# Token rows of 512 B instead of 520 B for the expert stage's DRAM buffer

### What is the reference?

```python
# 1: attention over pixels, embedding of 64 channels
f = softmax(theta @ phi / sqrt(64)); x = x + proj_w @ (f applied to x)
# 2: attention over tokens
t = tokens(x)
t = t + softmax((ln(t) Wq + bq)(ln(t) Wk + bk)^T / sqrt(128)) (ln(t) Wv + bv)
# 3: mixture of 8 experts, each token goes to its best two
z = ln(t); top_w, top_i = top_k(z @ Wg + bg, 2); top_w = softmax(top_w)
for e in range(8):
    h = gelu(z @ W1[e] + b1[e])                      # 128 -> 512
    out += w_dense[:, e:e+1] * (h @ W2[e] + b2[e])   # 512 -> 128
t = t + out
```

### What does the change do?

A row of zbuf shrinks from 260 f16 values (520 B) to 256 (512 B). The constant of channel 0 is no longer stored: its place in the high part holds the token's first expert, and its place in the low part the row's target, both as 16-bit integers. A scattered row is values 1 to 256 of ZZ, so a row is 127 high channels, first expert, 127 low channels, target. The constant thus belongs at partition 127 of the transposed tile: zT is preset there once by VectorE, ScalarE copies only partitions 0 to 126, and W1 is loaded with its row 0 (replaced by b1) at partition 127. A whole tile is loaded with rows 2p and 2p+1 in partition p, 1024 contiguous bytes, where it had rows p and p+128.

```diff
-ROW = 2 * P + 4   # stays for ZZ in SBUF
+SENT = 2 * P
-        ZN = ZZ[:, :, 2 * P:ROW].bitcast(I32)
+        first_of, row_of = (ZZ[:, :, k].bitcast(I16) for k in (P, 2 * P))
...
-        zbuf = nc.dram_tensor("zbuf", [E * CAP + E * P, ROW], F16, kind="Internal").ap()
+        zbuf = nc.dram_tensor("zbuf", [E * CAP + E * P, SENT], F16, kind="Internal").ap()
...
-                sp.dma_start(Xw.rearrange("p (e h) -> p e h", e=E), W1.rearrange("e d h -> d e h")).then_inc(w1_in, 16)
+                sp.dma_start(Xw[0:P - 1].rearrange("p (e h) -> p e h", e=E),
+                             W1.rearrange("e d h -> d e h")[1:P]).then_inc(w1_in, 16)
...
-                sp.dma_start(rows_[:, 0:2 * P], zer[:]).then_inc(pad_done, 16)
-                sp.dma_start(rows_[:, 2 * P:ROW], padid[:, e].bitcast(F16)).then_inc(pad_done, 16)
+                sp.dma_start(rows_[:, 0:SENT - 2], pad[:, 0:SENT - 2]).then_inc(pad_done, 16)
+                sp.dma_start(rows_[:, SENT - 2:], pad_row16[:, e, :].bitcast(F16)).then_inc(pad_done, 16)
...
-                    sp.dma_start(tin[:, b], zbuf[ds(r * TR, TR), :].rearrange("(q p) r -> p q r", q=2)) \
+                    sp.dma_start(tin[:, b], zbuf[ds(r * TR, TR), :].rearrange("(p q) r -> p q r", q=2)) \
...
-                        in_=ZZ[:, t, :], in_offset=None).then_inc(scattered[t // T], 16)
+                        in_=ZZ[:, t, 1:1 + SENT], in_offset=None).then_inc(scattered[t // T], 16)
...
-                        for t in W10b:
-                            nc.gpsimd.memset(t[0:1, :], 0.0).then_inc(w1_zeroed, 1)
...
+            for t in W10b:                 # VectorE, before the first unit
+                nc.vector.memset(t[96:P, :], 0.0).then_inc(w1_zeroed, 1)
...
-                cp(zT[:, j % 2, :, r], FT[j % 2].rearrange("p (h r) -> p h r", h=2)[:, :, r]).then_inc(zt_ready, 1)
+                cp(zT[0:P - 1, j % 2, :, r], FT[j % 2].rearrange("p (h r) -> p h r", h=2)[0:P - 1, :, r]) \
+                    .then_inc(zt_ready, 1)
...
+                    for h in range(2):
+                        nc.vector.memset(zT[96:P, :, h, :], (CST, 0.0)[h]).then_inc(zt_preset, 1)
...
-                words = tin[:, j % IN_BUFS, :, 2 * P:ROW].bitcast(I32)
+                first_, row_ = (tin[:, j % IN_BUFS, :, k].bitcast(I16) for k in (P - 1, SENT - 1))
```

More of the change, by code:

```diff
@@ L24 @@
 I32 = mybir.dt.int32
+I16 = mybir.dt.int16
 U32 = mybir.dt.uint32
@@ L106, in build @@
         nvec = sb("nvec", [P, 1], F32)
-        svec = sb("svec", [P, 2], F32)
+        svec = sb("svec", [P, 1], F32)
         rec = sb("rec", [P, 1], F32)
@@ L147, in build @@
         spare = sb("spare", [P, 1], F32)
+        svec1 = sb("svec1", [P, 1], F32)
         WT = sb("WT", [P, 2, TT], F32)
-        padid = sb("padid", [P, PADS, 2], I32)
-        zer = sb("zer", [P, 2 * P], F16)
+        token_row = sb("token_row", [P, TT], I32)
+        pad_row = sb("pad_row", [P, PADS], I32)
+        pad_row16 = sb("pad_row16", [P, PADS, 2], I16)
+        pad = sb("pad", [P, SENT], F16)
         EH0, EH1 = (EH[:, j].rearrange("p a b -> p (a b)") for j in range(2))
@@ L185, in build @@
         Xg = Xw.rearrange("p (g d) -> p g d", g=E * HC)
-        tin = EH0[:, 0:IN_BUFS * 2 * ROW].rearrange("p (b q r) -> p b q r", q=2, r=ROW)
-        zT = EH0[:, IN_BUFS * 2 * ROW:IN_BUFS * 2 * ROW + 4 * TR].rearrange("p (b h r) -> p b h r", b=2, h=2)
+        tin = EH0[:, 0:IN_BUFS * 2 * SENT].rearrange("p (b q r) -> p b q r", q=2, r=SENT)
+        zT = EH0[:, IN_BUFS * 2 * SENT:IN_BUFS * 2 * SENT + 4 * TR].rearrange("p (b h r) -> p b h r", b=2, h=2)
         hh, hl = (EH1[:, at:at + 2 * HC * TR].rearrange("p (b r) -> p b r", b=2)
@@ L282, in build @@
         zt_ready = sem("zt_ready")
+        zt_preset = sem("zt_preset")
         h_full = sem("h_full")
@@ L447, in expert_first_rows @@
             def expert_first_rows():
+                sp.wait_ge(w1_zeroed, 2)
                 for e in range(E):
-                    sp.dma_start(W10b[e // PAIRS][:, e % PAIRS * HID:(e % PAIRS + 1) * HID],
-                                 W1[e, 0, :].partition_broadcast(P)).then_inc(w1_row_in, 16)
+                    sp.dma_start(W10b[e // PAIRS][0:P - 1, e % PAIRS * HID:(e % PAIRS + 1) * HID],
+                                 W1[e, 0, :].partition_broadcast(P - 1)).then_inc(w1_row_in, 16)
             def unused_tiles():
-                sp.wait_ge(iotas, 7)
+                sp.wait_ge(iotas, 9)
                 unused = zbuf[E * CAP:, :].rearrange("(n p) r -> n p r", p=P)
                 for n in range(E):
-                    sp.dma_start(unused[n, :, 0:2 * P], zer[:]).then_inc(pad_static, 16)
-                    sp.dma_start(unused[n, :, 2 * P:ROW], padid[:, E + n].bitcast(F16)).then_inc(pad_static, 16)
+                    sp.dma_start(unused[n, :, 0:SENT - 2], pad[:, 0:SENT - 2]).then_inc(pad_static, 16)
+                    sp.dma_start(unused[n, :, SENT - 2:], pad_row16[:, E + n, :].bitcast(F16)) \
+                        .then_inc(pad_static, 16)
             for m in range(UNITS):
@@ L477, in _, with pad_after @@
                     sp.wait_ge(w1_in, 16)
-                    sp.dma_start(Xw[0:1], b1).then_inc(w1_in, 16)
-            def pad(e):
+                    sp.dma_start(Xw[P - 1:P], b1).then_inc(w1_in, 16)
+            def pad_after(e):
                 r = sp.value_load(padrow[0:1, e:e + 1], min_val=e * CAP, max_val=e * CAP + TT * P)
                 rows_ = zbuf[ds(r, P), :]
-                sp.dma_start(rows_[:, 0:2 * P], zer[:]).then_inc(pad_done, 16)
-                sp.dma_start(rows_[:, 2 * P:ROW], padid[:, e].bitcast(F16)).then_inc(pad_done, 16)
+                sp.dma_start(rows_[:, 0:SENT - 2], pad[:, 0:SENT - 2]).then_inc(pad_done, 16)
+                sp.dma_start(rows_[:, SENT - 2:], pad_row16[:, e, :].bitcast(F16)).then_inc(pad_done, 16)
             def load_tile(j):
@@ L533, in _ @@
                 load_tile(j)
-                pad(j - FIRST)
+                pad_after(j - FIRST)
             sp.wait_ge(pad_done, 16 * 2 * E)
@@ L564, in _ @@
             iot = nc.gpsimd.iota
[L565 to L569, removed]
+            iot(token_row[:], [[2 * P, TT]], base=0, channel_multiplier=2).then_inc(iotas, 1)
+            iot(pad_row[:], [[P, PADS]], base=2 * TT * P - 1, channel_multiplier=1).then_inc(iotas, 1)
+            nc.gpsimd.memset(pad[:], 0.0).then_inc(iotas, 1)
+            nc.gpsimd.memset(svec1[:], WS).then_inc(iotas, 1)
+            pool.wait_ge(iotas, 4)
+            nc.gpsimd.affine_select(out=svec1[:], in_=svec1[:], compare_op=ALU.not_equal, fill=WS / CST, base=1 - P,
+                                    pattern=[[0, 1]], channel_multiplier=1).then_inc(iotas, 1)
+            nc.gpsimd.memset(pad[:, P - 1:P].bitcast(I16), 2 * E).then_inc(iotas, 1)
+            nc.gpsimd.tensor_copy(pad_row16[:, :, 1], pad_row[:]).then_inc(iotas, 1)
+            nc.gpsimd.tensor_copy(row_of, token_row[:]).then_inc(iotas, 1)
+            nc.gpsimd.memset(pad_row16[:, :, 0], 0).then_inc(iotas, 1)
             kw = dict(channel_multiplier=0, allow_small_or_imprecise_dtypes=True)
@@ L582, in _ @@
             pool.wait_ge(tri_zero, 1)
-            pool.wait_ge(iotas, 13)
+            pool.wait_ge(iotas, 18)
             nc.gpsimd.affine_select(out=tri[:], in_=tri[:], compare_op=ALU.is_gt, fill=0.0, base=0,
@@ L679, in _ @@
                         pool.wait_ge(w1_row_in, 16 * E)
-                        for t in W10b:
-                            nc.gpsimd.memset(t[0:1, :], 0.0).then_inc(w1_zeroed, 1)
-                        pool.wait_ge(w1_zeroed, 2)
                     def expert_rows(i):
@@ L1243, in rows_T @@
                 r = slice(0, len(halves(j)) * P)
-                cp(zT[:, j % 2, :, r], FT[j % 2].rearrange("p (h r) -> p h r", h=2)[:, :, r]).then_inc(zt_ready, 1)
+                if j == 0:
+                    act.wait_ge(zt_preset, 2)
+                cp(zT[0:P - 1, j % 2, :, r], FT[j % 2].rearrange("p (h r) -> p h r", h=2)[0:P - 1, :, r]) \
+                    .then_inc(zt_ready, 1)
             for s in STEPS:
@@ L1265, in first_weights @@
                     c = slice(i * S, (i + 1) * S)
-                    cp(W1H[:, c], Xw[:, c], svec[:, 1:2]).then_inc(wexp_scaled, 1)
+                    cp(W1H[:, c], Xw[:, c], svec1[:]).then_inc(wexp_scaled, 1)
                 def transposed(i):
@@ L1523, in _ @@
             nc.vector.memset(nvec[:], -1.0)
-            nc.vector.memset(svec[:, 0:1], 1.0)
-            nc.vector.memset(svec[:, 1:2], WS).then_inc(vecs, 1)
+            nc.vector.memset(svec[:], 1.0).then_inc(vecs, 1)
             nc.vector.memset(ones16[:], 1.0).then_inc(const_ready, 1)
@@ L1529, in _ @@
             nc.vector.memset(nvec[0:1, :], 0.0)
-            nc.vector.memset(svec[0:1, 0:1], 1.0 / CST)
-            nc.vector.memset(svec[0:1, 1:2], WS / CST).then_inc(vecs, 1)
+            nc.vector.memset(svec[0:1], 1.0 / CST).then_inc(vecs, 1)
             nc.vector.memset(VH[:, :, :, P:VW], 1.0)
@@ L1585, in _ @@
```

(10 more changed lines are left out.)

### What does the profiler show before the change?

One profiled execution on the slowest core, in us unless ns is written; L12 is line 12 of the kernel. 1 busy time (PEld: TensorE's weight loads), 2 busy tenths in 40 slices (PEclk: granted clock), 3 DMA queues, 4 the chain that ended last, 5 costly groups with the idle time before them and its releaser, 6 DMA issues. The chain is left out here.

```text
span 525.0 us, 12241 instructions
## 1 busy us (share of the span) xinstructions
PE 398.3 (76%) x3919; PEld 290.5 (55%) x3919; DVE 361.2 (69%) x1024; ACT 331.8 (63%) x650; POOL 299.4 (57%) x304
## 2 busy tenths in 40 slices
PE   4767699989998999988678451383587888999724
PEld 3433466756666676755456450260475677877512
DVE  3785799879899898889379460480465755555556
ACT  4678777858868777765677331450356667776534
POOL 9334555767778567557866737137442555555520
PEclk9987999989999999998889676685598999999965
DMA  5032114000000000410010113102132232221267
GB/s 200 2 92 69 22 28 156 4 1 0 1 2 1 2 1 2 118 45 22 22 42 27 48 47 101 27 23 71 46 82 67 62 83 63 82 83 56 76 212 250
DMA packets 31776, 30.68 MB, mean 58 GB/s; under 512 B 8678, under 2 KB 24953, under 8 KB 31721
## 3 DMA queue, kind: packets, MB, share of 16 engines
q1 hardware_dynamic: 27402, 21.05, 14.4%
q0 software_dynamic: 4320, 8.92, 5.0%
HBM read 17.87 MB, written 12.08 MB: 57 GB/s over the span
## 5 line engine op out<-in xcount | busy, mean ns | idle before, releaser
L1302 ACT ACTIVATE E<-SC 128x512 f32<-128x512 f32 x128 | 77.2, 603 | 44.4 <-PE SC L742 41.7
L742 PE MATMUL PV<-VH,EH 128*128 128x129 f16 x512 | 98.0, 230 | 8.8 <-DVE TOK L1803 8.8
L742 PE MATMUL SC<-QK 128*128 128x512 f16 x326 | 93.3, 393 | 8.9 <-ACT EH L1303 3.1
L742 PE MATMUL PV<-VH,EL 128*128 128x129 f16 x512 | 97.8, 227 | 0.0
L742 PE MATMUL PV<-VL,EH 128*128 128x128 f16 x512 | 97.7, 226 | 0.0
L605 POOL DMA_INDIRECT zbuf<-ZZ,posi x64 | 66.6, 1040 | 47.3 <-DVE posi L1642 29.8
L731 POOL DMA_INDIRECT ybuf<-EL,yid x55 | 53.2, 968 | 54.0 <-DVE EL L2052 42.7
L1761 DVE TENSOR_REDUCE mx<-MX 128x1 f32<-128x1024 f32 x56 | 68.2, 1217 | 19.7 <-PE MX L742 19.6
L1303 ACT ACTIVATE EH<-SC 128x512 f16<-128x512 f32 (+1 forms) x128 | 77.4, 605 | 0.0
L742 PE MATMUL MX<-QK,EH 128*128 x568 | 61.7, 250 | 13.1 <-issue 11.7
L657 POOL TENSOR_TENSOR EL<-E,EH 128x1024 f16<-128x1024 f32 (+1 forms) x28 | 59.6, 2130 | 14.5 <-ACT EH L1303 14.3
(11 more groups left out here) (254 smaller groups left out, 895.5 us busy)
## 6 DMA issues: line engine op xcount, KB each, us to landing
EH<-zbuf SPq DMA_DIRECT2D x28, 130.0 KB
X<-in_x_dram SPq DMA_DIRECT2D x4, 512.0 KB, 5.5
X<-in_L_ffn_W_dram SPq DMA_DIRECT2D x1, 2048.0 KB
EL<-ybuf SPq DMA_DIRECT2D x4, 512.0 KB, 4.1
out_dram<-X SPq DMA_DIRECT2D x8, 256.0 KB, 3.4
W1H<-in_L_ffn_W_dram SPq DMA_DIRECT2D x4, 256.0 KB, 4.7
W1L<-in_L_ffn_W_dram SPq DMA_DIRECT2D x4, 256.0 KB, 6.6
zbuf<-zer SPq DMA_DIRECT2D x16, 64.0 KB, 1.8
```

Source lines behind the costliest of these rows:

```text
L742: return nc.tensor.matmul(o, w, r, start=start, stop=stop)
L1302: nc.scalar.activation(E32h[h][:, p, :], SC[:, p, :], ACT.Exp, scale=sc)
```

### What were the times without the change?

| what | us |
|---|---|
| median of 3 runs | 530.18 (526.11 to 537.96) |
| the profiled execution, its own time | 526.7 |
| span in the profile | 525.0 |
| PE busy | 398.3 (76%) |
| DVE busy | 361.2 (69%) |
| ACT busy | 331.8 (63%) |
| POOL busy | 299.4 (57%) |

### Faster or slower?

Run time went up by 24.4%.

The changed kernel takes 664.77 us (654.72 to 668.53, 10 runs) against 532.66 us (524.97 to 539.09) for the kernel before: 1.244 times the time, 95% interval 1.233 to 1.255. It is slower by 132 us. The profiled execution took 656.71 us, with a span of 655.0 us, 130.0 us more than the span before. Ratios here leave disturbed runs of either kernel out, so they can differ a little from the ratio of the medians beside them.

What follows compares the result with a forecast made beforehand. The prediction took two standstills of TensorE, VectorE and ScalarE, while GpSimd issues scatters, as the bound, not row bandwidth. Its terms summed as 530.2 - 1 - 4 = 525 us, range 514 to 535 us.

Steps and rivals of the forecast that it cites:

- The odds: Chances given for the whole kernel: faster by over 2% 0.25, within 2% 0.65, slower by over 2% 0.10.
- the strongest way to the other side: Scatters read rows starting on an odd pair of bytes; both holes grow by a quarter, 9 us, giving 539 us.
- the two standstills beside the scatters: About 314 to 333 and 353 to 374 us: TensorE, VectorE, ScalarE nearly idle; VectorE waits 14.3 and 20.7 us, on the path.
- 64 scatters of 1.04 us on GpSimd: Scatters to zbuf: their number and their 1.04 us each on GpSimd stay unchanged.
- tile loads come in half as many, larger pieces: 28 whole-tile loads, 128 pieces of 1024 B for 256 of 520 B: first hole may lose 2 to 6 us.
- the work at the start: Extra work on VectorE and GpSimd at the start lands in idle time.
- the memsets taken from GpSimd and put on VectorE: Two taken from GpSimd, two small ones put on VectorE: under 2 us together and mostly hidden.

### Why was the prediction wrong?

**The cause of the slowdown.** The change moves the constant channel to partition 127, so two kinds of loads of the experts' first weights, W1, now go to 127 partitions instead of 128: eight broadcasts of its row 0, 254 KB each, whose line the printed diff leaves out, and one load of its other rows, 2032 KB. Such a transfer runs at 25 to 26 GB/s with a DMA share of 0.07, about one engine of sixteen: its 2 KB packets take 84 ns each, as before, but at most two are in flight, where over 128 partitions up to 20 are. The load of 2032 KB took 82 us in this way; cut into one of 112 and one of 15 partitions it took 9.7 us. All of them stand in SyncE's queue ahead of the 1 KB rows of attention maxima, which TensorE needs; it waited 64.5 us and 59.3 us for such a row, 123.7 of the 132 us. With both kinds cut into 112 and 15 partitions, and nothing else of the change taken back, the kernel was level with the kernel before on one chip (537.35 against 534.38 us, ratio 1.006, 0.999 to 1.013) and near it on another (549.18 against 550.18 us by the medians, 1.022 by the ratio, 1.014 to 1.030). With only the broadcasts sent to 127 partitions in the kernel before, it took 618.83 us against 550.18, and TensorE waited 62.8 us for one row of maxima.

The Trainium skill says this ahead of any run: "DMA: Bandwidth & Descriptors", section "Why a DMA increments its semaphore by 16 and not by 1", has the number of engines as the largest k up to 16 that divides the slowest dimension (of a size other than 1) of both access patterns, with 127 partitions as an example for 1. The trace agrees by the share of 0.07 and the two packets in flight. By the same rule 112 = 7 x 16 gives 16 engines, and 15 partitions give 15; the trace agrees in so far as the cut load had ten or more packets in flight for 8.2 of its 9.7 us.

**The step that failed.** The prediction counted the change's work only around the scatters and the tile loads and in small memsets. It left out the loads of W1 altogether, a term put at nothing without a reason, where the runs showed 123.7 us of waiting. By bytes these loads are the same less one part in 128; what had changed was the number of engines that the bytes are shared out among. The odds went wrong with it: slower by over 2% stood at 0.10, and the strongest way to the other side was put in the scatters from an odd place in SBUF, at 539 us. That way is not there: the scatters took 1042 ns each on GpSimd against 1040, and the standstills beside them did not grow.

**The expert stage.** The prediction said that the two standstills beside the scatters, 14.3 and 20.7 us long before, lie on the path, and that 64 scatters of 1.04 us on GpSimd stay. The second is right, at 1042 ns each, and the standstills stayed as well, 14.2 and 19.3 us; that they set the time, and what makes them, no run shows. It expected the first to shrink by 2 to 6 us because tile loads come in half as many, larger pieces. That term was about nothing: with W1's loads cut, the kernel took 533.92 us with the pieces put back to 256 of 512 B and 537.35 us with the larger ones, and the first standstill was 12.2 and 12.8 us.

**What was called hidden.** The prediction put the work at the start in idle time, and the memsets taken from GpSimd and put on VectorE at under 2 us together. They are larger: GpSimd's two took 1.79 us each, and VectorE's two at the start, over 32 partitions, take 1.76 us each; the other two on VectorE take 0.8 us together. The kernel with only the W1 loads mended is at 1.006 times the time before, so all of this costs at most about 1% on that chip with all else of the change; the other chip's 1.022 leaves room for more, and it was not taken apart.

**What stays open.** TensorE's two long waits make 123.7 us of 132. In them, and for a while after, TensorE's granted clock was at its lower level of 1.2 GHz (0.50 in the waits; 0.74 as a mean over 120 to 135 us, just behind the first), and a pair of 128x512 matmuls took 1.04 us after the second, where such a pair took 0.60 us before the first; that may account for some of the other 8 us, but no run separates it. Nor was it tried whether the waits would go if the small rows had a queue of their own: GpSimd waited 62.3 us as well, for a small load that is issued only when the W1 load has landed, so the second, at least, might have come back as that wait.

### What carries over to other kernels?

When a change alters how many partitions a transfer covers, work out how it is shared among the DMA engines before its bytes: going from 128 to 127 took the kernel from 533 to 665 us here, and 112 + 15 gave that back, to 3% or better, without touching the layout. Look for such transfers in the whole diff, the one-time weight loads too, and at what small, urgent transfers stand behind them in the same queue. In this profile the sign was a DMA share near 1/16, held steady while all engines stood idle.

### What did the runs show of the hardware that was not expected?

- A DMA issue can hold up the engine that issues it: of eight transfers of 254 KB that ran at 25 GB/s, SyncE issued the first in 0.45 us, but each from the third on took 10.3 to 10.4 us, the time in which one of them moves. Over 128 partitions an issue took 0.4 to 1.4 us.
- A small DMA can pay in full for large ones ahead: a row of 1 KB landed in 1.9 us as a median, and in 69.9 us at worst in the changed kernel, against 2.7 us at worst before.
- The same kernel differs by chip: the kernel before had a median of 534.38 us on one chip and of 550.18 us on another, so only comparisons on one chip say anything about 2%.
